# Attention of a batch as one sequence of 128 tiles, transposed y in the ring of the transposed probabilities

**Profile.** One profiled execution on the slowest core, in us unless ns is written; L12 is line 12 of the kernel. 1 busy time (PEld: TensorE's weight loads), 2 busy tenths in 40 slices (PEclk: granted clock), 3 DMA queues, 4 the chain that ended last, 5 costly groups with the idle time before them and its releaser, 6 DMA issues.

```text
span 7317.1 us, 135980 instructions
## 1 busy us (share of the span) xinstructions
PE 6329.8 (87%) x43360; PEld 4061.0 (55%) x43360; DVE 5947.7 (81%) x7137; ACT 4700.3 (64%) x6673; POOL 3147.3 (43%) x1533
## 2 busy tenths in 40 slices
PE   6998799987989879989799888898799987999878
PEld 2664457644575546745467445664457644575544
DVE  0678988789887998869978799778988799887995
ACT  2665677566675666746767467665677566675664
POOL 0105771067601774019730388105771067601773
PEclk9999899998999989999899998999899998999989
DMA  3425783367823777238752387425783367823676
GB/s 143 142 76 163 180 202 108 104 161 169 235 59 132 162 173 202 71 129 183 181 164 82 133 204 182 128 75 164 179 203 107 106 161 169 234 59 132 163 173 176
DMA packets 432975, 1092.28 MB, mean 149 GB/s; under 512 B 50056, under 2 KB 50184, under 8 KB 428000
## 3 DMA queue, kind: packets, MB, share of 16 engines
q1 hardware_dynamic: 256672, 671.49, 28.0%
q0 software_dynamic: 157120, 378.04, 26.6%
q10 hardware_dynamic: 18432, 33.56, 1.3%
HBM read 564.39 MB, written 250.10 MB: 111 GB/s over the span
## 4 chain that ended last, share of the span: by engine, by line
PE 70%; issue 10%; DVE 8%; DMA 4%; ACT 3%; POOL 3%; DVEq 1%; SPq 1%; ACTq 0%; POOLq 0%
PE ps L1233 43%; PE ps L1486 11%; PE ps L1334 9%; PE ps L1283 3%; POOL area_s L675 3%; DMA z_keep<-z_st 2%; DVE area_h L1156 2%; DVE area_s L1041 1%; PE ps L1285 1%; ACT k_stack L778 1%; DVE area_dt L1144 1%; PE ps L1435 1%; DMA k_stack<-qk_keep 1%; DMA area_acc<-area_w 1%; DVE area_u L1050 1%
## 5 line engine op out<-in xcount | busy, mean ns | idle before, releaser
L675 POOL TENSOR_TENSOR area_s<-area_u,area_s 128x1024 f32<-128x1024 f32 x1024 | 2537.0, 2547 | 667.3 <-DVE area_u L1147 385.0
L1156 DVE TENSOR_TENSOR_SCAN area_h<-ps,area_s 128x1024 f32<-128x1024 f32 x1024 | 2333.9, 2279 | 32.8 <-POOL area_s L675 19.1
L1486 PEld LDWEIGHTS ps<-ident,area_h 128*128 128x128 f32 x8192 | 1009.8, 151 | 960.8 <-DVE area_acc L1166 480.2
L1486 PE MATMUL ps<-ident,area_h 128*128 128x128 f32 x8192 | 1201.9, 294 | 383.3 <-DVE area_h L1156 205.7
L802 ACT ACTIVATE area_s<-area_s,negmax 128x1024 f32<-128x1024 f32 x1024 | 1177.3, 1150 | 519.8 <-DVE negmax L1041 517.4
L1041 DVE CUSTOM_DVE_ANT_0 area_s<-ps,area_dt 128x1024 f32<-128x1024 f32 x1024 | 1241.5, 1215 | 169.5 <-PE ps L1233 118.3
L662 POOL TENSOR_TENSOR area_s<-area_s 128x1024 f32<-128x1024 f32 x64 | 176.3, 2754 | 2651.8 <-ACT area_s L847 2651.8
L874 ACT ACTIVATE ps<-area_dt,negA 128x1024 f32<-128x1024 f32 x1024 | 1145.9, 1120 | 236.7 <-DVE area_h L1156 119.7
L860 ACT ACTIVATE area_w<-ps,C_nat 128x512 f32<-128x512 f32 x1024 | 704.4, 688 | 827.7 <-PE ps L1486 814.1
L1334 PE MATMUL ps<-ident,area_s 128*128 128x128 f32 x8192 | 1091.0, 277 | 16.6 <-ACT area_s L802 16.6
L1334 PEld LDWEIGHTS ps<-ident,area_s 128*128 128x128 f32 x8192 | 973.1, 143 | 168.7 <-issue 24.7
(11 more groups left out here) (125 smaller groups left out, 5598.8 us busy)
## 6 DMA issues: line engine op xcount, KB each, us to landing
area_acc<-area_w POOLq DMA_DIRECT2D x256, 1024.0 KB, 8.7
area_s<-b_rows SPq DMA_DIRECT2D x256, 512.0 KB, 5.1
q_stack<-qk_keep SPq DMA_DIRECT2D x520, 128.0 KB, 2.6
k_stack<-qk_keep SPq DMA_DIRECT2D x520, 128.0 KB, 3.2
qk_keep<-q_stack SPq DMA_DIRECT2D x144, 256.0 KB, 4.7
qk_keep<-k_stack SPq DMA_DIRECT2D x144, 256.0 KB, 5.2
area_s<-z_keep SPq DMA_DIRECT2D x72, 512.0 KB, 4.4
y_keep<-area_acc POOLq DMA_DIRECT2D x8, 4096.0 KB, 14.6
```

Source lines behind the costliest of these rows:

```text
L675: pool.tensor_tensor(dbu[:, dl % 2, :], U[:, k // (NS * DL) * DL + dl, :], bb[:, q, :], ALU.mult).then_inc(s_dbu.sem, 1)
L1156: v.tensor_tensor_scan(out=hs[:, q, dl, :], data0=banks(2 * (dl % 2)), data1=dbu[:, dl % 2, :], initial=0.0, op0=ALU.mult, op1=ALU.add).th ...
L1486: last = nc.tensor.transpose(ps[:, 4 + n % 2, dl * P:(dl + 1) * P], hs[:, r % 2, dl, n * P:(n + 1) * P], ident[:, :])
```

**Timings so far.**

| what | value |
|---|---|
| time, median of 3 runs | 7325.14 us (7324.45 to 7329.71) |
| the profiled execution's own time | 7318.66 us |
| its span | 7317.1 us |
| TensorE matmul busy | 6329.8 us (87%) |
| VectorE busy | 5947.7 us (81%) |
| ScalarE busy | 4700.3 us (64%) |
| GpSimd busy | 3147.3 us (43%) |
| granted TensorE clock, mean | 0.93 |

**Computes.**

```python
xn = layer_norm(x, norm_w, norm_b)
q = (xn @ q_w + q_b).reshape(Bx, Tx, H, -1)
k = (xn @ k_w + k_b).reshape(Bx, Tx, H, -1)
att = jnp.einsum('bnhl,bmhl->bnmh', q, k)
att = att + (1.0 - mask) * -1000000.0
att = jax.nn.softmax(att, axis=2)
v = ((xn @ v_w + v_b) * src_mask[:, :, None]).reshape(Bx, Tx, H, -1)
y = jnp.einsum('bnmh,bmhl->bnhl', att, v).reshape(Bx, Tx, Dx)
...
h = layer_norm(y, sb_norm_w, sb_norm_b) * (1.0 + scale) + shift
```

**Change tried.** The three functions that worked off one group are replaced by one straight sequence of 128 tiles for each batch, on TensorE, VectorE and ScalarE alike; the loop over the groups on VectorE and ScalarE is gone. The transposed y leaves bank 6: it takes its turn, once for every 4 tiles, in the ring of the three banks 4, 5 and 7, between the transposes of the probabilities, and each use of a bank waits for the copy that emptied it three uses earlier (`ring_free`). The product with V no longer waits for the divided y of the half before. A half is 4 tiles.

```diff
-PT_BANKS = (4, 5, 7)
+ALL = G * TILES
+RING = (4, 5, 7)
+
+
+def ring_order():
+
+    order = []
+    for t in range(ALL):
+        order += [("dve", t), ("act", t)]
+        if t >= 2 * HALF - 1 and t % HALF == HALF - 1:
+            order.append(("y", t // HALF - 1))
+    return order + [("y", ALL // HALF - 1)]
+
+
+RING_ORDER = ring_order()
+RING_AT = {use: i for i, use in enumerate(RING_ORDER)}
+
+
+def ring_bank(*use):
+
+    return RING[RING_AT[use] % len(RING)]
...
-                def attend_act(g, last):
-                    for s in range(M_LAG, TILES + T_LAG):
-                        t = s - M_LAG
-                        if t < TILES:
-                            act.wait_ge(*s_mx.at(b, g * TILES + t + 1))
-                            nc.scalar.activation(S[:, t % SR, :], S[:, t % SR, :], ACT.Exp, scale=-1.0,
-                                                 bias=negmax[:, t:t + 1], accum_out=den[:, t:t + 1]).then_inc(s_ex.sem, 1)
-                        t = s - T_LAG
-                        if t >= 0:
-                            act.wait_ge(*s_pt.at(b, g * (2 * TILES) + 2 * t + 2))
-                            if t % HALF == 0:
-                                half = t // HALF
-                                if half >= 2:
-                                    act.wait_ge(*s_av.at(b, g * (2 * HG) + half - 1))
-                            c = t % HALF
-                            nc.scalar.activation(PT[:, (t // HALF) % 2, HALF:NT, c * P:(c + 1) * P],
-                                                 ps[:, PT_BANKS[(2 * t + 1) % 3], :].rearrange("p (m c) -> p m c", m=HALF),
-                                                 ACT.Copy).then_inc(s_pa.sem, 1)
-
-                with act.Fori(0, G - 1) as g:
-                    attend_act(g, False)
-                attend_act(G - 1, True)
+                for s in range(M_LAG, ALL + T_LAG):
+                    t = s - M_LAG
+                    if t < ALL:
+                        act.wait_ge(*s_mx.at(b, t + 1))
+                        nc.scalar.activation(S[:, t % SR, :], S[:, t % SR, :], ACT.Exp, scale=-1.0,
+                                             bias=negmax[:, t % TILES:t % TILES + 1],
+                                             accum_out=den[:, t % TILES:t % TILES + 1]).then_inc(s_ex.sem, 1)
+                    t = s - T_LAG
+                    if t >= 0:
+                        act.wait_ge(*s_pt.at(b, 2 * t + 2))
+                        if t % HALF == 0 and t >= 2 * HALF:
+                            act.wait_ge(*s_av.at(b, t // HALF - 1))
+                        c = t % HALF
+                        nc.scalar.activation(PT[:, (t // HALF) % 2, HALF:NT, c * P:(c + 1) * P],
+                                             ps[:, ring_bank("act", t), :].rearrange("p (m c) -> p m c", m=HALF),
+                                             ACT.Copy).then_inc(s_pa.sem, 1)
...
-                def attend_dve(g, last):
-                    for s in range(M_LAG, TILES + Y_LAG):
-                        t = s - M_LAG
-                        if t < TILES:
-                            dve.wait_ge(*s_sc.at(b, g * TILES + t + 1))
-                            if t >= SR:
-
-                                dve.wait_ge(*s_pt.at(b, g * (2 * TILES) + 2 * (t - SR + 1)))
-                            dve.nop(nofuse=True)
-                            v.tensor_tensor_reduce(out=S[:, t % SR, :], in0=banks(2 * (t % 2)), in1=mask_add,
-                                                   scale=-1.0, scalar=3.0e38, op0=ALU.add, op1=ALU.min,
-                                                   accum_out=negmax[:, t:t + 1]).then_inc(s_mx.sem, 1)
-                        t = s - Y_LAG
-                        if t >= 0 and t % HALF == HALF - 1:
-                            half = t // HALF
-                            j, hf = half // 2, half % 2
-                            dve.wait_ge(*s_yt.at(b, g * (2 * HG) + half + 1))
-                            dve.wait_ge(*s_rd.at(b, g * (2 * HG) + half + 1))
...
-                with dve.Fori(0, G - 1) as g:
-                    attend_dve(g, False)
-                attend_dve(G - 1, True)
+                for s in range(M_LAG, ALL + Y_LAG):
+                    t = s - M_LAG
+                    if t < ALL:
+                        dve.wait_ge(*s_sc.at(b, t + 1))
+                        if t >= SR:
+                            dve.wait_ge(*s_pt.at(b, 2 * (t - SR + 1)))
+                        dve.nop(nofuse=True)
+                        v.tensor_tensor_reduce(out=S[:, t % SR, :], in0=banks(2 * (t % 2)), in1=mask_add,
+                                               scale=-1.0, scalar=3.0e38, op0=ALU.add, op1=ALU.min,
+                                               accum_out=negmax[:, t % TILES:t % TILES + 1]).then_inc(s_mx.sem, 1)
+                    t = s - Y_LAG
+                    if t >= 0 and t % HALF == HALF - 1:
+                        half = t // HALF
+                        head, hf = half // 2, half % 2
+                        dve.wait_ge(*s_yt.at(b, half + 1))
+                        dve.wait_ge(*s_rd.at(b, half + 1))
+                        at = t % TILES
+                        v.tensor_tensor(Y[:, hf * HALF:(hf + 1) * HALF, head * HD:(head + 1) * HD],
+                                        ps[:, ring_bank("y", half), 0:P].rearrange("p (c l) -> p c l", l=HD),
+                                        rden[:, at - 3:at + 1].unsqueeze(2).to_broadcast([P, HALF, HD]), ALU.mult
+                                        ).then_inc(s_yn.sem, 1)
+                    t = s - C_LAG
+                    if 0 <= t < ALL and t % HALF == HALF - 1:
+                        half = t // HALF
+                        dve.wait_ge(*s_av.at(b, half + 1))
+                        if half >= 2:
+                            dve.wait_ge(*s_yt.at(b, half - 1))
+                        v.tensor_copy(yT[:, half % 2, :], ps[:, 6, 0:P]).then_inc(s_yc.sem, 1)
+                        dve.wait_ge(*s_ex.at(b, t + 1))
+                        at = t % TILES
+                        v.reciprocal(rden[:, at - 3:at + 1], den[:, at - 3:at + 1]).then_inc(s_rd.sem, 1)
+                    t = s - T_LAG
+                    if 0 <= t < ALL:
+                        dve.wait_ge(*s_pt.at(b, 2 * t + 1))
+                        if t % HALF == 0 and t >= 2 * HALF:
+                            dve.wait_ge(*s_av.at(b, t // HALF - 1))
+                        c = t % HALF
+                        v.tensor_copy(PT[:, (t // HALF) % 2, 0:HALF, c * P:(c + 1) * P],
+                                      ps[:, ring_bank("dve", t), :].rearrange("p (m c) -> p m c", m=HALF)
+                                      ).then_inc(s_pv.sem, 1)
+                    if s == ALL - HALF + Y_LAG:
+
+                        dve.wait_ge(*s_yn.at(b, G * HG * 2 - 1))
+                        for n in range(HALF):
+                            row_stats(n1, Y, n)
+                        inverse_var(n1, b, 0)
...
-                def scores(g, s):
-
-                    j, n = s // NT, s % NT
+                def scores(s):
+
+                    head, n = s // NT, s % NT
                     if n == 0:
-                        pe.wait_ge(*s_stk[j % 2].at(b, g * 256 + 128 * (j // 2 + 1)))
-                    if s >= 2 or not isinstance(g, int) or g:
-                        pe.wait_ge(*s_mx.at(b, g * TILES + s - 1))
+                        pe.wait_ge(*s_stk[head % 2].at(b, 128 * (head // 2 + 1)))
+                    if s >= 2:
+                        pe.wait_ge(*s_mx.at(b, s - 1))
                     for th in range(TB):
-                        done = mm(ps[:, 2 * (s % 2) + th, :], q_stack[:, j % 2, n * P:(n + 1) * P],
-                                  k_stack[:, j % 2, th * 512:(th + 1) * 512], 0, 0)
+                        done = mm(ps[:, 2 * (s % 2) + th, :], q_stack[:, head % 2, n * P:(n + 1) * P],
+                                  k_stack[:, head % 2, th * 512:(th + 1) * 512], 0, 0)
                     done.then_inc(s_sc.sem, 1)
 
-                def attend_pe(g, last_group):
-                    for s in range(TILES + Y_LAG):
-                        if 2 <= s < TILES:
-                            scores(g, s)
-                        t = s - T_LAG
-                        if 0 <= t < TILES:
-                            pe.wait_ge(*s_ex.at(b, g * TILES + t + 1))
-                            for c in range(2):
-                                if t > 1 - c:
-                                    pe.wait_ge(*(s_pv if c else s_pa).at(b, g * TILES + t - 1 + c))
-                                for m in range(HALF):
-                                    last = nc.tensor.transpose(ps[:, PT_BANKS[(2 * t + c) % 3], m * P:(m + 1) * P],
-                                                               S[:, t % SR, (c * HALF + m) * P:(c * HALF + m + 1) * P],
-                                                               ident[:, :])
-                                last.then_inc(s_pt.sem, 1)
```

(95 more changed lines are left out.)

**Outcome.** The kernel now needs 2.2% less time.

| what | before | after |
|---|---|---|
| time, median | 7324.80 us (4 runs) | 7164.97 us (4 runs, 7160.22 to 7165.77) |
| ratio after / before, 95% interval | | 0.9779 [0.9762, 0.9796] |
| span of the profiled execution | 7317.1 us | 7158.7 us |
| TensorE matmul busy | 6329.8 us | 6334.7 us |
| granted TensorE clock, mean | 0.93 | 0.934 |

A forecast was written before the change was run, and what follows sets the result against it. TensorE was taken to set the attention's pace, 8.62 us per four tiles, with group boundaries adding idle time on the path. The sum was 7325 - 132 (boundaries) + 20 (ring) = 7213 us, range 7180 to 7255 us.

The forecast's parts named there:

- the forecast of the direction: Whole kernel: chances of 0.94 faster, 0.03 within 0.2%, and 0.03 slower.
- The pace in the middle of a group: Attention, mid-group: TensorE sets the pace, four tiles take 8.62 us, its only wait for another engine 0.33 us.
- What the boundaries cost: Three group boundaries per batch: 290.2 us less 273.7 leaves 16.5 us, all removed, 132 us over 8 batches.
- a stall of VectorE at the turn of its group loop: At the group loop's turn VectorE stands 3.17 us for nothing the profile shows, only 0.28 us on leaving it.
- a drain of 4.0 us: Third group's start to fourth's: 72.97 us, 4.0 over 69.0, the price of a boundary without the stall.
- The ring: Transposed y among the transposes: the 0.33 us wait goes, copy waits come; loss 0.08 us per period, 20 us.
- best case for the ring: Ring's loss per period was put between nothing and 0.15 us; the best end is no loss.
- Its rival, a slower cycle: Ring locks three engines into a slower cycle, 0.6 us more per period, 154 us, giving 7347; chance of slower 0.03.
- The mechanism: After the transposed y, the second half of that step's transposes would wait for ScalarE's copy, ending at 2071.03.
- the two durations: Behind the copy's end at 2071.03: transposes start near 2071.15, product with V follows about 0.15 us after old 2071.73.

**Why the forecast of the direction held and its size did not.**

The change brought 160 us, and the main cause is the end of the boundaries between groups of heads: of the 24 boundaries (three in each of 8 batches) 16 were turns of the group loop, and at each of the 24 the pipeline drained and filled again. With the batch as one sequence and the transposed y left in its old bank, the kernel took 7183.7 us against 7325.7 before, 142 us of the 160. With y in the ring of three banks besides, it took 7165.0 us: the other 19.

**The pace in the middle of a group.** The forecast read 8.62 us for four tiles (a period), set by TensorE, with one wait of 0.33 us for VectorE. That held: the sequence without the ring has a median period of 8.61 us.

**What the boundaries cost.** The forecast took 16.5 us per batch, the time from first to last maximum less 127 steps at the pace of the middle, 132 us in all. Measured 142. From first to last maximum of a batch the sequence without the ring takes in the mean 2189.1 / 8 = 273.6 us, where the forecast had 273.7; but the batch that it read, at 290.2 us, was below the mean of the kernel before, 2327.0 / 8 = 290.9, which makes 5 of the missing 10 us. The other 5 lie outside this part of the batches or within the scatter, and are not explained.

**What a boundary is made of.** The forecast saw a stall of VectorE at the turn of its group loop and a drain of 4.0 us besides. Both are there. With only the group loop of VectorE and ScalarE written out the kernel took 7258.2 us: 67.5 us are the loop, and going on to the one sequence brings another 74.5, the drain. But the drain costs 3.0 us and not 4.0. The interval of 72.97 us from the third group's start to the fourth's, from which the 4.0 were worked out, holds the slow restart after the turn just before it; with the loop written out the interval is 71.92. The turn costs more than its stall. By the time from first to last maximum, 62.8 us went with 16 turns, 3.9 us each, and 2.7 of these are the stall (11.78 us in the mean from a group's last maximum to the next group's first, against 9.07). The other 1.2 us come behind it: in the third batch's second turn the third maximum came 0.7 us late against the first, as TensorE, after it had stood 3.86 us, worked through a stretch of 3.3 us at a granted clock of 0.50, the 1.2 GHz level. Without the loop it stood 0.97 us at the same place and the clock stayed at 1.00. Since the forecast used the sum of the whole stretch, this wrong split did not change its total.

On the clock the Trainium skill, page "TensorE: Matmul & The Clock Gate", section "Loop structure matters more than you think", says that a loop nest in which TensorE waits for a long DMA before every matmul lets it go cold. The wait here was a single one and for VectorE, but the trace agrees that standing idle lowers the clock: 0.50 around the restart from the stand of 3.86 us and 1.00 behind the one of 0.97 us.

**The ring.** This is the step that failed. The forecast said that the ring would cost more than the wait that it removes, 0.08 us per period and 20 us in all, with the product with V 0.15 us later than in the old timeline. It gains instead: the period falls from 8.62 to 8.55 us, the ring alone, with groups and loops as before, makes the kernel 20.7 us faster, and on top of the sequence it brings 19 us. The forecast's best case for the ring was no loss, 7325 - 132 = 7193 us in all, and its range ended at 7180; a gain was not allowed for. Its rival, a slower cycle with 0.6 us more in every period, did not come about either. The sign was wrong, worth 39 of the 48 us between 7213 and 7165; nearly all of the rest is the 10 us of the boundaries. The mechanism was seen rightly: ScalarE's copy does hold the second half of the transposes. Only the two durations added behind it were too long. In the changed kernel the held transposes start 0.05 us after the copy ends, where the forecast allowed 0.12, and the product starts 0.59 us after them (2056.49 - 2055.90), where it allowed 0.73: 0.55 for the transposes and 0.18 behind them. In the old timeline's times the copy ends at 2071.03, so with the measured durations the product starts at 2071.03 + 0.05 + 0.59 = 2071.67, before its old 2071.73. The trace of before had rows near to both durations:

```profile
2066.80 1.03 PE L1334 MATMUL ps<-ident,area_s 128*128 128x128 f32 x8
...
2067.76 0.65 PE L1233 MATMUL ps<-area_h,area_u 128*32 128x128 f32 x16
...
2114.37 0.29 DVE L1062 COPY area_w<-ps 128x128 f32<-128x128 f32 x1 [2.19 <-PE ps L1233]
...
2114.71 0.14 PEld L1361 LDWEIGHTS ps<-ident,area_w 128*128 128x128 f32 x1 [0.67 <-DVE area_w L1062]
```

A weight load that waited for a copy, though one of VectorE, starts 0.05 us after it ends (2114.66 to 2114.71). Eight transposes that nothing holds have the product 0.96 us behind their start. As one takes 0.27 us, they follow each other every (1.03 - 0.27) / 7 = 0.11 us, so from the fifth to the product it is about 0.96 - 0.43 = 0.53 us. An estimate from these rows, 2071.03 + 0.05 + 0.53 = 2071.61, has the sign of the measurement.

**Why the ring brings 0.07 us where the wait had been 0.33.** Another wait on the same path ends just ahead of it. In the changed kernel the weight loads of the second half of the transposes stand 0.31 us for ScalarE's copy, right before the product. When the wait for the divided y was put back into the changed kernel, it took 7183.9 us, the same as the sequence without the ring, 7183.7. The ring's own wait thus costs nothing beside the old one; take the old one away and it is what is left, ending 0.06 us sooner. A kernel with neither was not tried, since with three banks the transposes must wait for a copy to empty them.

**What to carry to other kernels.**

Price the boundary of a pipelined section as the time over all its steps less the steps at the pace of the middle, over all instances and not one; it takes in drain, refill, the turn of a loop and a slow restart behind it, whichever way they divide. When a wait goes, ask which wait on the same path would have ended next, and compare both ends to a few hundredths of a microsecond from a place in the trace where the same two instructions follow each other: here 0.07 of 0.33 us came through. A loop around a long body on an engine that feeds TensorE is worth writing out where the turn falls on the path; here each turn showed as idle time put down to "issue" with a packet on the instruction queue in it.

**What the runs showed of the hardware that was not expected.**

- One turn of a loop on VectorE and ScalarE cost about 3.9 us here (62.8 us for 16 turns), 2.7 of them, in the mean, a stall of VectorE with one instruction packet on queue 14 in it; leaving the same loop cost no stall. 380 such packets became 362 with the loops gone.
- Around the restart of TensorE from a stand of 3.86 us lay a stretch of 3.3 us at a granted clock of 0.50, the 1.2 GHz level; a stand of 0.97 us was followed by none. All 16 turns (3.6 to 3.9 us) and all 32 boundaries without one (0.96 to 0.98 us) were alike in this. The stall of one engine was thus paid a second time on another.
